# Loads split in two, later tables made behind the first stage, and buffers cleared without waits

**Profile.** How to read it: one execution, slowest core, us unless ns; L and a number is a source line. 1 busy time by engine, 2 the same in 40 slices (tenths; PEclk the granted TensorE clock), 3 DMA queues, 4 the chain that set the end, 5 groups by cost and what they waited for, 6 DMA issues and landing times.

```text
span 1740.8 us, 40909 instructions
## 1 busy us (share of the span) xinstructions
PE 1312.3 (75%) x15370; PEld 909.0 (52%) x15385; DVE 1194.6 (69%) x2584; ACT 698.7 (40%) x1447; POOL 790.3 (45%) x966
## 2 busy tenths in 40 slices
PE   4878859878888877799996886655888761898820
PEld 2656536556656556456664555553555561565510
DVE  4986859963389846389895784134778723898867
ACT  1543435543345533234342452331555520555510
POOL 2553357741177713245552562424556515566610
PEclk9998979997789989799998996786999965999965
DMA  8000000000000000000000001112000013000000
GB/s 317 1 1 1 0 0 1 0 1 20 0 1 0 0 13 0 18 1 0 0 0 1 1 1 30 40 41 108 0 1 1 1 40 32 1 0 1 0 2 24
DMA packets 17871, 30.53 MB, mean 18 GB/s; under 512 B 4213, under 2 KB 14069, under 8 KB 17030
## 3 DMA queue, kind: packets, MB, share of 16 engines
q1 hardware_dynamic: 15878, 25.59, 4.2%
q0 software_dynamic: 1920, 3.94, 1.5%
HBM read 24.54 MB, written 4.98 MB: 17 GB/s over the span
## 4 chain that ended last, share of the span: by engine, by line
PE 42%; DVE 20%; issue 17%; POOL 12%; ACT 5%; DMA 1%; another core or an unknown queue 1%; SPq 1%; POOLq 0%; DVEq 0%; ACTq 0%
PE ps L314 34%; DVE maxima L407 5%; PE ps L430 4%; DVE arena L409 3%; POOL inv_norm L829 3%; PE ps L764 3%; ACT arena L417 2%; POOL arena L494 2%; POOL arena L834 2%; DVE heads_out L706 2%; DVE sq_sum L968 1%; POOL arena L1790 1%; POOL rstd L348 1%; DVE gate L1638 1%
## 5 line engine op out<-in xcount | busy, mean ns | idle before, releaser
L314 PE MATMUL ps<-arena 64*64 64x64 f32 (+5 forms) x7937 | 384.7, 277 | 51.5 <-issue 15.1
L314 PEld LDWEIGHTS ps<-arena 64*64 64x64 f32 (+4 forms) x7937 | 239.3, 132 | 180.4 <-issue 130.4
L494 POOL TENSOR_TENSOR arena<-arena,w_const 128x1024 f32<-128x1024 f32 x96 | 182.5, 1903 | 150.6 <-DVE arena L691 64.8
L407 DVE TENSOR_REDUCE maxima<-ps 128x16 f32<-128x1024 f32 (+1 forms) x144 | 158.6, 1101 | 52.3 <-PE ps L314 49.6
L417 ACT ACTIVATE arena<-arena 128x1024 f32<-128x1024 f32 (+1 forms) x144 | 138.7, 963 | 126.1 <-DVE arena L409 125.4
L430 PE MATMUL ps<-w_const,arena 128*128 128x128 f32 x1024 | 143.2, 281 | 37.5 <-ACT arena L417 32.6
L409 DVE TENSOR_TENSOR arena<-ps,maxima 128x1024 f32<-128x1024 f32 (+1 forms) x144 | 159.3, 1106 | 4.9
L829 POOL TENSOR_TENSOR inv_norm<-sq_floor,minus_half 128x16 f32<-128x16 f32 x32 | 121.9, 3809 | 78.4 <-DVE sq_floor L971 78.4
L424 ACT COPY arena<-ps 128x1024 f32<-128x1024 f32 (+1 forms) x144 | 131.4, 913 | 51.4 <-PE ps L430 50.8
L430 PEld LDWEIGHTS ps<-w_const,arena 128*128 128x128 f32 x1024 | 115.7, 144 | 59.9 <-ACT arena L417 42.7
L348 POOL TENSOR_TENSOR rstd<-var_eps,minus_half 128x1 f32<-128x1 f32 x144 | 79.8, 568 | 140.7 <-DVE var_eps L390 65.6
(11 more groups left out here) (301 smaller groups left out, 2679.8 us busy)
## 6 DMA issues: line engine op xcount, KB each, us to landing
experts<-in_pack_moe SPq DMA_DIRECT2D x2, 4180.0 KB, 19.4
w_fa<-in_pack_fa SPq DMA_DIRECT2D x2, 1024.0 KB, 11.8
moe_in<-state SPq DMA_DIRECT2D x2, 1024.0 KB, 5.4
w_a<-in_pack_a SPq DMA_DIRECT2D x1, 1824.0 KB, 16.9
moe_out<-arena SPq DMA_DIRECT2D x5, 256.0 KB, 2.3
w_fg<-in_pack_fg SPq DMA_DIRECT2D x2, 537.0 KB, 12.3
ctxT<-in_ctxT SPq DMA_DIRECT2D x1, 1024.0 KB, 7.8
out<-state SPq DMA_DIRECT2D x1, 1024.0 KB, 5.1
```

Source lines behind the costliest of these rows:

```text
L314: return nc.tensor.matmul(o, lhsT, rhs, start=start, stop=stop, skip_group_check=True)
L407: nc.vector.reduce_max(mx, sc, X_AXIS).then_inc(signal["max_ready"], 1)
L494: nc.gpsimd.tensor_tensor(keys_wide(s).rearrange("p (b h t) -> p b h t", b=SEQS, h=8), key8(s).rearrange("p (b t) -> p b t", b=SEQS).unsqu ...
```

**Timings so far.**

| what | value |
| --- | --- |
| time, median of 3 runs | 1723.0 us (1722.15 to 1731.67) |
| the profiled execution's own time | 1742.72 us |
| span of the profiled execution | 1740.8 us |
| mean granted TensorE clock | 0.882 of full speed |
| busy share: PE, DVE, ACT, POOL | 75%, 69%, 40%, 45% |
| PE busy, 0 to 20 us / 20 to 40 us / 40 to 110 us | 1.04 / 13.90 / 63.58 us |
| DVE busy, the same stretches | 3.07 / 11.55 / 66.36 us |
| mean DMA rate, 0 to 20 us / 20 to 40 us | 259 / 428 GB/s |

**Task.**

```python
Q, K, V = x @ Wq.T + bq, x @ Wk.T + bk, x @ Wv.T + bv      # 16 heads of 8 features, Q and K rotated
scores = jnp.einsum('bhqd,bhkd->bhqk', Q, K) * scale       # causal
o = jnp.einsum('bhqk,bhkd->bhqd', softmax(scores), V)
x = layernorm(x + concat(o) @ Wo.T + bo)                   # then 11 more blocks
```

**Change tried.** The constants are loaded in two parts and x in two parts, in another order. VectorE makes only the tables of the first block ahead of it; the others are made behind the first block's last tile (`late_tables`), so their inputs move to another part of the scratch memory. GpSimd clears the value buffers of the first block without a wait and waits for x and the tables behind that. ScalarE does one copy of a small tile before its first wait.

```diff
-        pads_int = arena[:, 0:TILES * S].bitcast(I32).rearrange("p (t k) -> p t k", t=TILES)
-        mask_int = arena[:, 1024:1024 + S].bitcast(I32)
-        own_u8 = arena[:, 1088:1088 + S // 4].bitcast(U8)
-        weights["scales"] = arena[:, 1152:1152 + 512]
+        pads_int = big(1, 7, TILES * S).bitcast(I32).rearrange("p (t k) -> p t k", t=TILES)
+        late = big(0, 7, VALUES64)
...
         def narrow_pool(pool):
             def run(phases):
-                pool.wait_ge(ctx_loaded, 16)
-                pool.wait_ge(tile_done, 2 + 16 * phases[0])
+                if phases[0] != L0_ATTN:
+                    pool.wait_ge(ctx_loaded, 16)
+                    pool.wait_ge(tile_done, 2 + 16 * phases[0])
                 for s in STREAMS:
                     last = nc.gpsimd.memset(big(s, 4, 8 * 96), 0.0)
                 last.then_inc(values_blank, 1)
+                if phases[0] == L0_ATTN:
+                    pool.wait_ge(x_loaded, 16)
+                    pool.wait_ge(tables_ready, 1)
...
+                            if front.ph == L0_ATTN and isinstance(front.v, int) and front.v + s == 2:
+                                pool.wait_ge(x_rest_loaded, 16)
...
+        def late_tables(dve):
+            dve.wait_ge(const_rest_loaded, 16)
+            dve.wait_ge(loaded["scales"], 16)
+            dve.wait_ge(masks_loaded, 4 * 16)
+            for l in range(2):
+                nc.vector.tensor_tensor(rope_f[l][:, :], part("const", "rope_xpos"),
+                                        weights["scales"][:, l * 256:(l + 1) * 256], ALU.mult)
+            nc.vector.tensor_scalar(own16[:, :], own_u8[:, :], 0.0, OFF, ALU.is_equal, ALU.mult)
+            nc.vector.tensor_scalar(seq_add[:, :], mask_int[:, :], 0.0, OFF, ALU.is_equal, ALU.mult)
+            nc.vector.tensor_scalar(pads16[:, :, :], pads_int, 0.0, OFF, ALU.is_equal, ALU.mult)\
+                .then_inc(setup_done, 1)
+            dve.wait_ge(setup_done, 2)
+            nc.vector.tensor_tensor(pads16[:, :, :], pads16[:, :, :],
+                                    seq_add[:, :].unsqueeze(1).broadcast_to([P, TILES, S]), ALU.min)
+
         def narrow_vector(dve):
...
                 piped3(dve, phases, body)
+                if L0_ATTN in phases:
+                    late_tables(dve)
...
         def _(sp):
-            sp.dma_start(weights["const"][:, :], packs["const"][0]).then_inc(loaded["const"], 16)
+            head = sum(packs["const"][1][n][1] for n in ("ident", "causal", "own_head", "rope8"))
+            x_tiles = dram["x"].rearrange("(t p) d -> p t d", p=P)
+            sp.dma_start(weights["const"][:, 0:head], packs["const"][0][:, 0:head]).then_inc(loaded["const"], 16)
+            sp.dma_start(weights["rows"][:, :], packs["rows"][0]).then_inc(loaded["rows"], 16)
+            sp.dma_start(state[:, 0:2, :], x_tiles[:, 0:2, :]).then_inc(x_loaded, 16)
             sp.dma_start(weights["a0"][:, :], packs["a0"][0]).then_inc(loaded["a0"], 16)
-            sp.dma_start(state[:, :, :], dram["x"].rearrange("(t p) d -> p t d", p=P)).then_inc(x_loaded, 16)
-            sp.dma_start(weights["rows"][:, :], packs["rows"][0]).then_inc(loaded["rows"], 16)
+            sp.dma_start(state[:, 2:TILES, :], x_tiles[:, 2:TILES, :]).then_inc(x_rest_loaded, 16)
+            sp.dma_start(weights["const"][:, head:], packs["const"][0][:, head:]).then_inc(const_rest_loaded, 16)
...
         def _(pool):
-            pool.wait_ge(x_loaded, 16)
-            pool.wait_ge(tables_ready, 1)
...
         def _(act):
+            act.wait_ge(warm_set, 1)
+            nc.scalar.copy(warm[:, :], warm[:, :])
             act.wait_ge(tables_ready, 1)
...
         def _(dve):
-            dve.wait_ge(loaded["const"], 16)
-            dve.wait_ge(loaded["scales"], 16)
-            dve.wait_ge(masks_loaded, 4 * 16)
+            nc.vector.memset(warm[:, :], 0.0).then_inc(warm_set, 1)
             nc.vector.memset(ones_row[:, :], 1.0)
...
-            nc.vector.tensor_copy(ident16[:, :], ident)
...
-            last.then_inc(tables_ready, 1)
+                    nc.vector.memset(sum_cols[par * S:(par + 1) * S, odd, first:first + HD8], 1.0)
+            dve.wait_ge(loaded["const"], 16)
+            nc.vector.tensor_copy(ident16[:, :], ident)
+            nc.vector.tensor_copy(causal16[:, :], part("const", "causal")).then_inc(tables_ready, 1)
```

More of the change, by code:

```diff
@@ L175, in big @@
             return arena[:, at0:at0 + cols]
+        pads_int = big(1, 7, TILES * S).bitcast(I32).rearrange("p (t k) -> p t k", t=TILES)
+        late = big(0, 7, VALUES64)
+        mask_int = late[:, 0:S].bitcast(I32)
+        own_u8 = late[:, 64:64 + S // 4].bitcast(U8)
+        weights["scales"] = late[:, 128:128 + 512]
         xs = [sb(f"xs{s}", [P, D]) for s in STREAMS]
@@ L215, in program @@
         x_loaded, ctx_loaded, out_stored = sem("x_loaded"), sem("ctx_loaded"), sem("out_stored")
+        x_rest_loaded, const_rest_loaded, warm_set = sem("x_rest_loaded"), sem("const_rest_loaded"), sem("warm_set")
         loaded = {n: sem("loaded_" + n) for n in packs}
@@ L2452, in _ @@
             pe.wait_ge(loaded["const"], 16)
+            pe.wait_ge(tables_ready, 1)
             pe.wait_ge(loaded["rows"], 16)
-            pe.wait_ge(tables_ready, 1)
             narrow, glu = narrow_tensor(pe), glu_tensor(pe)
@@ L2471, in _ @@
         def _(dve):
-            dve.wait_ge(loaded["const"], 16)
-            dve.wait_ge(loaded["scales"], 16)
-            dve.wait_ge(masks_loaded, 4 * 16)
+            nc.vector.memset(warm[:, :], 0.0).then_inc(warm_set, 1)
             nc.vector.memset(ones_row[:, :], 1.0)
             nc.vector.memset(minus_half[:, :], -0.5)
-            nc.vector.memset(warm[:, :], 0.0)
             for s in STREAMS:
                 nc.vector.memset(shT[s][:, :], 0.0)
-            nc.vector.memset(sum_cols[:, :, :].rearrange("p o c -> p (o c)"), 0.0)
-            nc.vector.tensor_copy(ident16[:, :], ident)
[L2482 to L2489, removed]
+            nc.vector.memset(sum_cols[:, :, :].rearrange("p o c -> p (o c)"), 0.0).then_inc(setup_done, 1)
             dve.wait_ge(setup_done, 1)
-            nc.vector.tensor_tensor(pads16[:, :, :], pads16[:, :, :],
-                                    seq_add[:, :].unsqueeze(1).broadcast_to([P, TILES, S]), ALU.min)
             for par in range(2):
@@ L2495, in _ @@
                     first = odd * 16 + par * HD8
-                    last = nc.vector.memset(sum_cols[par * S:(par + 1) * S, odd, first:first + HD8], 1.0)
-            last.then_inc(tables_ready, 1)
+                    nc.vector.memset(sum_cols[par * S:(par + 1) * S, odd, first:first + HD8], 1.0)
+            dve.wait_ge(loaded["const"], 16)
+            nc.vector.tensor_copy(ident16[:, :], ident)
+            nc.vector.tensor_copy(causal16[:, :], part("const", "causal")).then_inc(tables_ready, 1)
             dve.wait_ge(tables_ready, 1)
```

**After the run.** Change in run time: -1.0%.

The changed kernel takes 1707.94 us (median of 10 runs, 1703.59 to 1715.69), the kernel before 1726.6 us on the same chip (median of 10, 1722.15 to 1734.12). The ratio is 0.9897 with a 95% interval of 0.9873 to 0.992: about 1% faster. Measured once more in a later series, the ratio was 0.9918 (0.9888 to 0.9948). The 1708.5 us that were predicted, over the 1723.0 us known then, are a ratio of 0.9916.

What follows compares the result with a forecast made beforehand. The start was taken as bound by loads; a0's landing (5.2 to 6.9 us), bias products (1.5) and copy (0.3) put x's first copy 13.7 to 15.2 us sooner than 22.50, giving 1708.5 us, between 1700 and 1716.

Steps and rivals of the forecast that it cites:

- The size: Start of the kernel: first copy of x starts at 7.3 to 8.8 us, a gain of 13.7 to 15.2 us.
- a0's landing: Start of the kernel: a0, issued fourth at about 2.2 us behind about 300 KB, is there between 5.2 and 6.9 us.
- one chain: Start: waits run through ctxT's landing, GpSimd's clearing (1.43 us) and ScalarE's table load (1.28 us) to the first copy, 22.50 us.
- SyncE's 3.90 us: Rows' load at the start: time spent waiting behind x's 2,048 short pieces; if the load's own, the gain is 11 us.
- they cost nothing: Before the second block: later tables, about 2.5 us of VectorE, fit into its 7.00 us idle and cost nothing.
- the rival: Whole kernel: TensorE's granted clock varies by execution; timed runs could end at 1728 us; within 0.5% had chance 0.12.

**Why the prediction was right.**

The main cause is that the first copy of x into the pipeline starts at 7.90 us instead of 22.50 us, 14.6 us sooner, with the same work behind it: neither the load of the context, with the clearing behind it, nor the tables of later blocks stand ahead of it any more. Over 1726.6 us that is a ratio of 0.9915; measured were 1707.94 us, in the range of 1700 to 1716 us, and a ratio of 0.9897 (0.9873 to 0.992) and, in a later series, 0.9918 (0.9888 to 0.9948).

- **The size.** The prediction had the first copy at 7.3 to 8.8 us, as the sum of a0's landing (5.2 to 6.9 us), the bias products (1.5 us) and their copy (0.3 us). The profile has 5.6 us, 1.50 us and 0.27 us. Each term held. The steps between them, for which the range left 0.1 to 0.3 us, took 0.5 us.
- **What was luck.** The 1708.5 us that were predicted came within 0.6 us of the median because two misses cancelled: the median of three runs from which it was counted, 1723.0 us, was 3.6 us under the 1726.6 us of ten, and the gain between the medians was 18.7 us and not 14.5 us.
- **The chain.** It named one chain through the load of the context, the clearing of the value buffers and ScalarE's table load. That was half of it. A second one, through the masks' load, VectorE's tables and the bias products, ended 0.28 us ahead of the first in the profile that the prediction was read from: the bias products end at 20.45 us (19.66 + 0.79), the clearing at 20.73 us (19.30 + 1.43). In a second execution of the same kernel the clearing itself waited last for the tables. With the wait for the context put back alone the first copy was at 19.54 us and the time at 1.0003 of the kernel before; with only the tables put ahead again, 19.32 us and 0.9981. Conversely, on the kernel before, the clearing without a wait alone (1.0015) and the later tables moved behind the first block alone (1.0009) brought nothing. Only both together opened the start. The predicted time did not suffer, since the change opened both chains and the sum was made of what stays.
- **The loads.** Both chains opened with the loads whole and in the old order gave a first copy at 11.48 us, so the split and the new order are worth 3.6 us of the 14.6. The prediction took SyncE's 3.90 us for the 5.6 KB of bias rows as time spent behind the many short pieces of x, and that is borne out: 2.86 us behind x with the loads whole, 0.32 us ahead of it in the changed kernel, and no more than 0.46 us for a load behind the context's 1,024 KB, which come in rows of 8 KB. The Trainium skill, page "SBUF — State Buffer", section "The DMA setup-cost knee", fits a load's time as 2 us plus its bytes at 436 GB/s; an estimate by that page for the 164 KB head is 2.4 us, and the trace agrees with 2.3 us.
- **The table load.** With ScalarE's early copy of a small tile taken out, its table load stood in the chain again for 1.28 us and the first copy of x was at 8.95 us. The Trainium skill, page "ScalarE: Activation LUTs", section "What ACT_TABLE_LOAD costs", gives about 1283 ns for the load, and the trace agrees; it adds 1380 ns of drain at a switch of set, which this first load does not show (ScalarE's copy starts 0.02 us behind it).
- **A step that failed: "they cost nothing".** The prediction put the later tables at nothing, because VectorE is idle for 7.00 us before the second block. The tables made behind the first block do fit into VectorE's idle time, but beside GpSimd's last norm they slow it: its two power operations take 1.64 us instead of 1.07 us, its two bias operations 1.27 us instead of 0.50 us, and the second block starts 0.76 us later. With the tables held back until GpSimd had staged the second block, both were at 1.06 and 0.50 us again. The mistake was to look at the idle time of the engine that does the work alone. The Trainium skill, page "SBUF — State Buffer", section "Who interferes with whom", says that VectorE and GpSimd share a pair of ports, which one of them holds for a whole instruction when VectorE works in a two-port mode, and that a VectorE instruction with two inputs in SBUF contends with a GpSimd instruction that reads SBUF. The trace agrees that GpSimd's operations take longer beside the tables; that the ports are the cause, and which of the table operations cost how much, no run here shows.
- **A step that failed: the rival.** The prediction put the 1742.7 us of the profiled execution, against a median of 1723.0 us, down to TensorE's granted clock. The second profile of the same kernel shows otherwise: the stretch from the first expert block's store of x to its first result took 65.0 us in the first profile and 46.5 us in the second, with TensorE, VectorE and ScalarE nearly still for about 16 us of the longer one. These 18.5 us are more than the whole difference of the two executions, 1742.72 - 1728.54 = 14.2 us. What was waited for stays open. The accident did not come back in eleven further profiles.
- **What is left of that rival.** The time of a run does go with its mean granted clock, only by less: of the ten runs of the changed kernel the four at 0.884 of full speed took 1713.26 to 1715.69 us, the six at 0.885 to 0.889 took 1703.59 to 1707.97 us. The kernel before has the same spread: of 24 runs on one chip the six at 0.888 or less took 1722.25 to 1729.06 us, the eleven at 0.890 or more 1713.97 to 1721.08 us. Whether the clock lengthens these runs, or a longer wait lowers their mean clock, no run here shows.
- **What the ratio holds beyond 14.6 us.** The first series has 1726.6 - 1707.94 = 18.7 us, the second 1726.26 - 1708.9 = 17.4 us between medians (14.2 us by the ratio of 0.9918), and single runs of one kernel on one chip lie up to 18 us apart (1712.89 to 1730.95 us with GpSimd's clearing without a wait as the only change). A gain of 14.6 us less 0.76 us is a ratio of 0.9920, at the upper end of the first interval and inside the second; what is above it was not tied to any part of the change. The stretch of the first expert block, 4 us shorter in both profiles of the changed kernel than in the second profile of the kernel before, is no part of it: with that clearing alone, which gains nothing, it is as short.

**What to carry to other kernels.**

Before a start is shortened, follow every chain that ends in the first useful instruction: here two of nearly equal length, removed one at a time, were worth nothing; removed together, with ScalarE's table load under the loads as well, they were worth 11 us. Load first what the first instruction reads, put a load of many short pieces behind the small ones, and do table loads and clearings while the loads fly. When work is moved into an engine's idle time, look at what the neighbouring engine does at that moment.

**What the runs showed of the hardware.**

- A load of 5.6 KB took SyncE 0.32 us to issue ahead of the load of x and 2.79 to 3.90 us behind it, in one queue: the issue itself waits. Behind a load of the same 1,024 KB as x, but in rows of 8 KB instead of 512 bytes, the next issue took 0.42 to 0.46 us.
- VectorE's table operations stretched GpSimd's small operations beside them: two power operations took 1.60 to 1.65 us instead of 1.06 to 1.07 us, two bias operations 1.06 to 1.27 us instead of 0.50 us, in every profile in which they met at the end of the first block.
- The first score products of a kernel do not always run at the same rate. The first eight of 64x512 took 1.82 to 1.99 us in ten of the twelve profiles and 1.09 us in the first profile of the kernel before and in the run with the clearing alone, while the granted clock in the rows of the changed kernel (16 to 18 us) and of the first profile of before (30 to 32 us) reads 1.00, the upper of its two levels, alike. The same program, the kernel before, shows both. These 0.9 us are part of why the stretch from the first copy to the start of the second block took from 107.8 to 111.4 us, with 107.8 and 110.7 us in the two profiles of the kernel before.
- In one execution TensorE, VectorE and ScalarE stood nearly still for about 16 us in the first expert block (2.07, 0.70 and 0.78 us busy from 1099 to 1115 us), which took 18.5 us more than in the next, for a reason that the profile does not name.
